# A mamba block with experts on one core: the first half's norm and expert choice run in the scan, dispatch rows by DMA

## The edit

The tokens' columns are reordered (`PAIRS`): the first half of the scan's columns is now the first two images of each of the two groups of four, in both directions, so that the first half of the tokens is complete after the third of the scan's four phases. (The backward direction runs its first half in units 32 to 47.) For this half the output projection, the norm, the logits and the choice run in units 52 to 62 of the scan. The expert loop takes all 16 experts for the first half of the tokens, and then all 16 for the second; projection, norm and choice of the second half are placed between its first 13 steps. The dispatch is no longer split and spread by matmul: it is turned, copied to SBUF, stored to a DRAM buffer as 32 rows, and each expert's two rows are read back by DMA to 64 partitions each, into a ring of four. Late experts' weights are loaded during the scan, those of the last eight up-projections at its end. The pair's weights come from tanh instead of exp and a reciprocal.

```diff
-SHARE_AT, DISPATCH_AT = 3, 5
+PAIRS = (0, 2, 1, 3)
+DRING = 4
...
+        lw3 = uflat[:, 0:LATE * CH].rearrange("p (e n) -> p e n", e=LATE)
+        lw12 = uflat[:, LATE * CH:LATE * (2 * HID + CH)].rearrange("p (e n) -> p e n", e=LATE)
...
+        dd = late_xs[0:BH * NE, 0:HALF]
+        gb = arena[:, 4, :].rearrange("p (k n) -> p k n", k=2)
+        dring = arena[:, 6:8, :].rearrange("p a (k n) -> p (a k) n", k=2)
+
+        acc = xsb[:, :, :].rearrange("p b n -> p (b n)")
...
+        def place(b, t):
+
+            return (BH * (t // 4) + b) * BANK + (t % 4) * P
...
-            sp.wait_ge(s_y, 8)
+            sp.wait_ge(s_h, 2 * NS)
             for e in range(0, LATE, 4):
-                sp.dma_start(lw12[:, e:e + 4, :], w12[EARLY + e:EARLY + e + 4].rearrange("e p n -> p e n")).then_inc(s_lwt, 16)
-                sp.dma_start(lw3[:, e:e + 4, :], w3[EARLY + e:EARLY + e + 4].rearrange("e p n -> p e n")).then_inc(s_lwt, 16)
-            for hb in range(2):
-                sp.wait_ge(s_acc, 2 * NE - 1 + hb)
+                sp.dma_start(lw3[:, e:e + 4, :], w3[EARLY + e:EARLY + e + 4].rearrange("e p n -> p e n")).then_inc(s_lwt[0], 16)
+            for e in range(0, LATE, 4):
+                if e == 4:
+                    sp.wait_ge(s_h, UNITS)
+                sp.dma_start(lw12[:, e:e + 4, :], w12[EARLY + e:EARLY + e + 4].rearrange("e p n -> p e n")
+                             ).then_inc(s_lwt[0 if e == 0 else 1], 16)
+
+            sp.wait_ge(s_prod, UNITS)
+            for n in range(2 * NE):
+                q, e, k = n // NE, n % NE, n % DRING
+                if e == 0:
+                    sp.wait_ge(s_drow, 16 * (q + 1))
+                if n >= DRING:
+                    sp.wait_ge(s_gat, n - DRING + 1)
                 for b in range(BH):
-                    sp.dma_start(out_dst(out, b, hb),
-                                 acc[b * CH:(b + 1) * CH, hb * BANK:(hb + 1) * BANK].rearrange("p (l n) -> p l n", n=HW)
-                                 ).then_inc(s_out, 16)
+                    sp.dma_start(dring[b * CH:(b + 1) * CH, k, :], bass.AP(tensor=drows.tensor, offset=(b * NE + e) * HALF + q * BANK,
+                                                                           ap=[[0, CH], [1, BANK]])).then_inc(s_dbc[k], 16)
+                if n == NE + DRING:
+                    store(sp, 0)
+            store(sp, 1)
...
-            def add_out(n, q, first):
-                cols = slice(q * BANK, (q + 1) * BANK)
+            for n in range(2 * NE):
+                if n % NE == 0:
+                    pool.wait_ge(s_acc0, n // NE + 1)
                 pool.wait_ge(s_gat, n + 1)
-                if not first:
-                    pool.wait_ge(s_acc, n - 1)
-                nc.gpsimd.tensor_tensor(acc[:, cols], acc[:, cols], tmpB[:, cols], ALU.add).then_inc(s_acc, 1)
-
-            pool.wait_ge(s_acc0, 2)
-            for q in range(2):
-                add_out(q, q, True)
-            with pool.Fori(1, NE) as e:
-                for q in range(2):
-                    add_out(2 * e + q, q, False)
+                if n % NE:
+                    pool.wait_ge(s_acc, n)
+                nc.gpsimd.tensor_tensor(half_cols(acc, n // NE), half_cols(acc, n // NE), gb[:, n % 2, :], ALU.add).then_inc(s_acc, 1)
...
+            def dispatch_rows(h):
+
+                act.wait_ge(s_dT, h + 1)
+                nc.scalar.copy(half_cols(dd, h), PB[0:BH * NE, 0:BANK]).then_inc(s_dsb, 1)
+                act.wait_ge(s_dsb, h + 1)
+                act.dma_start(bass.AP(tensor=drows.tensor, offset=h * BANK, ap=[[HALF, BH * NE], [1, BANK]]), half_cols(dd, h)
+                              ).then_inc(s_drow, 16)
+
             act.wait_ge(s_pads, 4)
             for m in range(UNITS):
                 ph, s = m // NS, m % NS
+                if m == 52:
+                    copy_out_proj(0)
+                elif m == 53:
+                    copy_out_proj(1)
+                elif m == 55:
+                    copy_base(0)
+                    square(0)
+                elif m == 58:
+                    root(0)
+                elif m == 59:
+                    copy_xf(0)
+                elif m == 61:
...
+                    copy_logits(0)
...
+            gap_tanh(0)
+            silu(0)
+            dispatch_rows(0)
+            for i in range(1, 2 * NE):
+                silu(i)
+                if i == 5:
+                    square(1)
+                elif i == 6:
+                    copy_base(1)
+                    root(1)
+                elif i == 8:
+                    copy_xf(1)
+                elif i == 9:
+                    copy_logits(1)
+                elif i == 12:
+                    gap_tanh(1)
+                elif i == 13:
+                    dispatch_rows(1)
...
+                if m == 52:
+                    out_proj_tiles(0)
+                    pe.wait_ge(s_og, 1)
+                elif m == 53:
+                    out_proj_tiles(1)
+                    pe.wait_ge(s_og, 2)
+                elif m == 55:
+                    turn_base(0)
+                    pe.wait_ge(s_acc0, 1)
+                elif m == 59:
+                    turn_xf(0)
+                    pe.wait_ge(s_xfsb, 1)
+                elif m == 61:
+                    logits(0)
+                    pe.wait_ge(s_lgs, 1)
...
+            def out_proj_tiles(i):
+
+                for t in (2 * i, 2 * i + 1):
+                    for b in range(BH):
+                        g = (t % 4) * BH + b
+                        for d in range(2):
+                            if d == 1:
+                                pe.wait_ge(s_y, 5 + t // 4 * 2 + (b if t >= 4 else 1))
+                            last = nc.tensor.matmul(PB[:, g * CH:(g + 1) * CH], zs[:, d, place(b, t):place(b, t) + P], outT[:, d, :],
+                                                    start=(d == 0), stop=(d == 1), skip_group_check=True)
+                last.then_inc(s_o, 1)
...
-                    last = nc.tensor.matmul(PB[b * CH:(b + 1) * CH, q * BANK:(q + 1) * BANK], sele[:, BH * e + b, :],
...
+            def first_factor(n):
+                if n:
+                    pe.wait_ge(s_sil, n)
+                factors(PA[:, 0:HALF], weights(n)[0][:, 0:HID], n // NE, s_h1)
+
+            def second_factor(n):
+                if n:
+                    pe.wait_ge(s_hid, n)
+                factors(PA[:, HALF:2 * HALF], weights(n)[0][:, HID:2 * HID], n // NE, s_h2)
+
+            def down(n):
+                k = n % 2
+                pe.wait_ge(s_hid, n + 1)
+                if n >= 2:
+                    pe.wait_ge(s_gat, n - 1)
+                for b in range(BH):
+                    last = nc.tensor.matmul(PB[b * CH:(b + 1) * CH, HALF + k * BANK:HALF + (k + 1) * BANK], weights(n)[1],
+                                            hid[:, k, b * BANK:(b + 1) * BANK], start=True, stop=True, skip_group_check=True)
+                last.then_inc(s_w3, 1)
+
             pe.wait_ge(s_ewt, 32 * EARLY)
-            for n in range(2 * EARLY):
-                if n >= 2:
-                    pe.wait_ge(s_sil, n - 1)
-                factors(PA[:, early_half(n)], ew12[:, n // 2, 0:HID], n % 2, s_h1)
-                if n == DISPATCH_AT:
-
-                    pe.wait_ge(s_disp, 1)
-                    for t in range(TILES):
-                        last = nc.tensor.transpose(PB[0:BCR, t * P:(t + 1) * P], d3[:, t].rearrange("p a r -> p (a r)"), ident)
-                    last.then_inc(s_dT, 1)
-
-            def first_factor(n, q, w):
-                pe.wait_ge(s_sil, n)
-                factors(PA[:, 0:HALF], w[:, 0:HID], q, s_h1)
-
-            def second_factor(n, q, w):
-                if isinstance(n, int) and n == 0:
-                    pe.wait_ge(s_sil, 2 * EARLY - 1)
-                else:
-                    pe.wait_ge(s_hid, n)
-                factors(PA[:, HALF:2 * HALF], w[:, HID:2 * HID], q, s_h2)
-
-            def spread(e, q):
-
-                if e:
-                    pe.wait_ge(s_dsb, 2 * e + (q - 1))
-                for b in range(BH):
-                    last = nc.tensor.matmul(PB[b * CH:(b + 1) * CH, q * BANK:(q + 1) * BANK], sele[:, BH * e + b, :],
-                                            dsp[:, q * BANK:(q + 1) * BANK], start=True, stop=True, skip_group_check=True)
-                last.then_inc(s_db, 1)
-
-            def down(e, q, w):
-
-                if not isinstance(e, int) or e:
-                    pe.wait_ge(s_gat, 2 * e + (q - 1))
-                pe.wait_ge(s_hid, 2 * e + (q + 1))
-                for b in range(BH):
-                    last = nc.tensor.matmul(PB[b * CH:(b + 1) * CH, HALF + q * BANK:HALF + (q + 1) * BANK], w,
-                                            hid[:, q, b * BANK:(b + 1) * BANK], start=True, stop=True, skip_group_check=True)
-                last.then_inc(s_w3, 1)
-
-            def early_expert(e):
-                second_factor(2 * e, 0, ew12[:, e, :])
-                if e:
```

(217 more changed lines are left out.)

181 lines of the change are left out of this document (56 added, 125 removed).

## The computation

```python
# x: (8 images, 64 channels, 16, 16); 2048 tokens of 64 channels
x = x + conv_gates(group_norm(x))               # three gates, mixed by a softmax
t = tokens(x)
xn = layer_norm(layer_norm(t)) * gamma + beta   # D_MODEL 64
for d in (forward, backward):                   # mamba, D_INNER 128, D_STATE 16
    xs, z = split(xn @ in_w[d]);  xs = silu(causal_conv(xs))
    dt, B, C = ...                              # projections of xs
    h = scan(exp(dt * A), dt * B * xs)          # along the 256 tokens of an image, for each of 16 states
    y[d] = (sum_s(h * C) + xs * D) * silu(z)
t = t + layer_norm(t) + y[0] @ out_w[0] + y[1] @ out_w[1]
f = layer_norm(t)
p, idx = top_k(softmax(f @ gate_w + gate_b), 2);  p = p / sum(p)
dispatch = sum(one_hot(idx, 16) * p)            # (tokens, 16 experts)
out = t + sum_e dispatch[:, e] * ((silu(f @ w1[e]) * (f @ w2[e])) @ w3[e])   # all 16 computed, hidden 128
```

## Where the time went without the edit

| | |
|---|---|
| time, median of 3 runs | 455.56 us (452.4 to 458.05) |
| time of the profiled execution | 455.03 us |
| its span | 453.2 us |
| TensorE busy in the span | 367.0 us (81%) |
| VectorE busy | 332.7 us (73%) |
| ScalarE busy | 260.4 us (57%) |
| GpSimd busy | 250.8 us (55%) |
| granted TensorE clock, mean | 0.949 of full |

### One profiled run, no edit

One profiled execution on the slowest core, in us unless ns is written; L12 is line 12 of the kernel. 1 busy time (PEld: TensorE's weight loads), 2 busy tenths in 40 slices (PEclk: granted clock), 3 DMA queues, 4 the chain that ended last, 5 costly groups with the idle time before them and its releaser, 6 DMA issues.

```text
span 453.2 us, 4616 instructions
## 1 busy us (share of the span) xinstructions
PE 367.0 (81%) x1538; PEld 156.6 (35%) x1538; DVE 332.7 (73%) x325; ACT 260.4 (57%) x302; POOL 250.8 (55%) x135
## 2 busy tenths in 40 slices
PE   1587998177978788978877778888987899999994
PEld 0555732022323332333333223333742223333331
DVE  2867507269899988889999897999666766556553
ACT  1427337976666765767667665776049334554552
POOL 2300001048898979799898987997300253443443
PEclk9959799779799998899999999999999999999999
DMA  9300001000000000000000000000240000000002
GB/s 177 98 2 1 1 0 46 23 0 1 0 0 0 1 1 0 1 1 1 0 0 0 0 1 0 0 0 3 60 115 0 0 1 0 0 1 0 1 0 46
DMA packets 11492, 6.64 MB, mean 15 GB/s; under 512 B 7104, under 2 KB 11200, under 8 KB 11472
## 3 DMA queue, kind: packets, MB, share of 16 engines
q1 hardware_dynamic: 8800, 5.11, 4.5%
q10 hardware_dynamic: 2672, 1.26, 1.5%
HBM read 5.06 MB, written 0.52 MB: 12 GB/s over the span
## 4 chain that ended last, share of the span: by engine, by line
PE 40%; POOL 21%; DVE 19%; ACT 10%; issue 7%; DMA 1%; DVEq 0%; SPq 0%; POOLq 0%; ACTq 0%
POOL arena L334 17%; PE PA L842 12%; DVE arena L1148 9%; PE PB L769 7%; PE PB L883 5%; POOL xnT L345 3%; PE PB L873 2%; DVE dt L1241 2%; ACT xnT L520 2%; PE PA L689 2%; PE PB L689 2%; PE PA L654 2%; PE PB L674 1%; PE PB L762 1%; PE PA L794 1%
## 5 line engine op out<-in xcount | busy, mean ns | idle before, releaser
L334 POOL TENSOR_TENSOR arena<-arena 128x1024 f32<-128x1024 f32 x64 | 155.5, 2440 | 27.6 <-DVE arena L1148 16.7
L769 PE MATMUL PB<-arena,cst 128*128 128x512 f32 x252 | 124.5, 617 | 22.7 <-POOL arena L334 22.7
L1148 DVE TENSOR_TENSOR_SCAN arena<-arena,PA 128x1024 f32<-128x1024 f32 x44 | 100.6, 2287 | 8.0 <-ACT arena L507 5.9
L359 POOL TENSOR_TENSOR xnT<-xnT,tmpB 128x512 f32<-128x512 f32 x32 | 40.6, 1270 | 86.8 <-DVE tmpB L1249 86.8
L512 ACT COPY arena<-PB 128x1024 f32<-128x1024 f32 x64 | 64.7, 1010 | 41.2 <-POOL arena L334 24.5
L769 PEld LDWEIGHTS PB<-arena,cst 128*128 128x128 f32 x252 | 47.2, 194 | 71.7 <-issue 33.4
L1143 DVE TENSOR_TENSOR PA<-u,PA 128x1024 f32<-128x1024 f32 x44 | 53.5, 1215 | 16.8 <-PE PA L752 16.8
L345 POOL TENSOR_TENSOR xnT<-u,xnT 128x1024 f32<-128x1024 f32 x20 | 47.2, 2359 | 16.3 <-ACT xnT L520 16.3
L1241 DVE TENSOR_TENSOR dt<-dt,PA 128x1024 f32<-128x1024 f32 x24 | 29.3, 1221 | 31.1 <-ACT dt L576 31.1
L762 PE MATMUL PB<-bc,sel 96*128 96x512 bf16 x128 | 39.3, 389 | 15.2 <-ACT xnT L520 14.1
L507 ACT ACTIVATE arena<-dt,Aneg 128x1020 f32<-128x1020 f32 x44 | 50.6, 1150 | 0.0
(11 more groups left out here) (225 smaller groups left out, 394.2 us busy)
## 6 DMA issues: line engine op xcount, KB each, us to landing
u<-in_w SPq DMA_DIRECT2D x3, 512.0 KB, 4.9
arena<-in_kband ACTq DMA_DIRECT2D x2, 272.0 KB, 7.3
xsb<-in_x SPq DMA_DIRECT2D x2, 256.0 KB, 4.9
row<-in_rows SPq DMA_DIRECT2D x1, 512.0 KB, 6.0
early_w<-in_w SPq DMA_DIRECT2D x4, 128.0 KB, 4.9
out<-xnT SPq DMA_DIRECT2D x4, 128.0 KB, 2.4
wp<-in_wpack ACTq DMA_DIRECT2D x1, 388.0 KB, 8.7
bc<-v SPq DMA_DIRECT2D x12, 32.0 KB, 1.9
```

Of the source, the lines that this page charges most:

```text
L334: nc.gpsimd.tensor_tensor(prod[:, k, :], hst[:, k, :], csb[:, k, :], ALU.mult).then_inc(s_prod, 1)
L359: nc.gpsimd.tensor_tensor(acc[:, cols], acc[:, cols], tmpB[:, cols], ALU.add).then_inc(s_acc, 1)
L769: last = nc.tensor.matmul(PB[:, HALF + q * BANK:HALF + (q + 1) * BANK], ident, prod[:, k, q * BANK:(q + 1) * BANK], start=False, stop=stop ...
L1148: nc.vector.tensor_tensor_scan(scan_order(hst[:, k, :], d), scan_order(decay, d), scan_order(slot, d), 0.0, ALU.mult, ALU.add).then_inc(s_ ...
```

## Measured

New time over old: 1.0514, so slower.

The change makes the kernel slower: 478.67 us (median of 4 runs, 477.98 to 480.4) against 455.66 us in the same comparison, a ratio of 1.0514 with a 95% interval of 1.0459 to 1.0569. The forecast was 441 us, 430 to 453.

A forecast was written before the change was run, and what follows sets the result against it. A 27.3 us serial chain follows the scan, then TensorE paces the expert steps. Forecast: scan end 329 us, then 9.5, 86 (31 steps of 2.78), about 7 and 7.5 us tail: 439 us span, 441 us time, range 430 to 453.

The forecast's parts named there:

- a scan that ends 9 us later: End of the last scan: moved operations beyond the slack, with stalls for ScalarE and TensorE, put it 9 us later, at 329 us.
- the moved half is about 18 small VectorE operations of 0.3 to 0.7 us: In the scan: the half of the serial chain moved there is about 18 VectorE operations, an estimated 10 us.
- an estimated 10 us, of which the slack takes about 3: In the scan, VectorE busy 45.76 of 50 us: the moved operations take 10 us, about 3 of it absorbed by slack.
- The stalls for ScalarE and TensorE: In the scan: stalls counted, without a size of their own, within the 9 us by which the scan ends later.
- about 7 us for the second half's matmuls and for VectorE bursts: In the expert loop: 7 us for the second half's matmuls and VectorE bursts exceeding the 0.86 us of slack per step.
- The gain per step: In the expert loop: removing the 0.34 us dispatch spread from TensorE cuts each step from 3.12 to 2.78 us.
- The way to the other side that I named: In the scan: each of six inserts holds VectorE 3 us more, every engine waiting in order for one half bank; about 458 us.
- an estimated 9.5: After the scan: 9.5 us for dispatch, its turn, the DRAM store and first row read back, overlapped by a first expert step.

## Afterwards

### Why the prediction was wrong

The direction was wrong: I forecast 441 us, faster by 3%, and the kernel took 478.67 us, slower by 5.1%, and outside the range. The forecast was a scan that ends 9 us later and, from there to the end of the span, 110 us. The last part of the scan, from unit 51 of 64 (counted from 0) on, came out 24.0 us longer, and the rest at 135.0 us.

**The main cause is that VectorE's moved operations wait for GpSimd.** In the scan GpSimd runs 2.35 us products that read SBUF, and they start right when a scan ends, which is just where the change puts VectorE's small operations. Operations with two SBUF inputs, and small tensor_scalars, that were issued while such a product ran took until the product ended: 2.04 instead of 0.29 us, 2.78 instead of 0.69 us, 1.84 instead of 0.17 us. With GpSimd's instructions cut to 8 columns from the scan's unit 52 on (the rest of these sums left out) in both kernels, every one of them was back at the short time, and the distance between the kernels fell from 23.0 to 4.9 us (one run of each cut kernel). The scan's part of it fell by 11.4 us; the rest lies in the step after the scan (the first product for the dispatch, 2.40 instead of 0.29 us) and in the expert loop, where GpSimd's additions last 1.27 us and widen six small operations by 5 us. With the first half's chain put behind the scan, where GpSimd is idle, the same operations took 0.17, 0.29 and 0.69 us too, with nothing of GpSimd's work left out.

The Trainium skill says the same (SBUF — State Buffer, "Who interferes with whom"): VectorE's second read port is GpSimd's, so an instruction with two SBUF inputs contends with a GpSimd instruction that reads SBUF; the one issued first holds the shared ports for the whole of it and the other blocks, while reductions do not contend. The trace agrees, by the durations: 2.04 us for the comparison, 0.28 us for the reduction in the midst of the same product, and once the other way round, a product of 2.72 us (288.62 us) instead of 2.35, issued while VectorE's first addition of the moved chain ran.

**The step that failed first** was that "the moved half is about 18 small VectorE operations of 0.3 to 0.7 us", "an estimated 10 us, of which the slack takes about 3". The durations were those of operations that ran with GpSimd idle, and they were right for that case: with GpSimd cut, the 25 operations before the end of the scan took 8.2 us. Beside whole GpSimd products they took 19.9 us. The slack was read from a stretch in the middle of the scan; in the stretch to which the work moved VectorE was busy for 39.74 of 41.47 us and GpSimd for 35.00. The multiplications and scans of the 64 units read one operand from PSUM; most of the moved operations read SBUF alone. The stalls for ScalarE and TensorE were mis-sized as well: the 9 us leave 2 us for them, and they took 4.1. The scans of units 52 and 53 start 5.0 and 4.7 us after the ones before, because ScalarE waits for TensorE's output projection and copies it before it computes the next decay; from unit 51 to unit 53 that is 4.1 us more than before. With GpSimd cut in both kernels the stretch was still 12.6 us longer, about the 8.2 and the 4.1 together: the slack took next to nothing.

**The second step that failed** was "about 7 us for the second half's matmuls and for VectorE bursts". The first twelve steps took 64.3 us, 29 us more than at the steady 2.93 us. I had weighed busy times against slack, but these are waits in order: TensorE's queue had each turn of the second half before the next expert's matmuls, and VectorE reaches the operation that feeds it only after the weighting of the same step. TensorE stood 3.24, 6.37 and 4.92 us before three of these turns. With these four insertions one step later, and nothing else changed, twelve steps took 52.0 us and the ratio fell from 1.0514 to 1.0208. With GpSimd cut alone they took 57.2 us, and with both 45.3 us, 10 us over the steady pace. The clock belongs to this: after the waits of 3.24, 6.37 and 4.92 us the up-projections took 3.79, 3.29 and 3.25 us instead of 1.99, 4.4 us in these three groups alone, with a granted clock of 0.50 to 0.59 around them. I had taken all steps at full clock. How much the clock costs by itself was not tried apart from the waits.

**The gain per step was half of what I said.** Removing the spread of the dispatch from TensorE was to save 0.34 us a step. The step went from 3.12 to 2.93 us, not to 2.78; that is 4.7 us over 31 steps. In the chain of waits the spread had 0.34 us and the down-projection behind it 0.86 us, and 1.01 us without the spread. In the timelines, from start to start, the spread had 0.24 us and the down-projection 0.96 and then 1.01 us. So most of the difference is that the two overlapped, and the spread had held TensorE for less than the 0.34 us. Why the last 0.05 us remain was not tried.

**The way to the other side that I named** (every one of six inserts holds VectorE for 3 us more, since all engines wait in order for the same half bank) had the right place and, by accident, about the right size for the scan: 9 + 18 = 27 us, and 24.0 us came. But its reason was waiting in order, of which the trace shows 4.1 us at units 52 and 53; 11.4 us were the waits for GpSimd. It left the expert loop out, so even it gave no more than 458 us.

What was right: the rows by DMA cost nothing that the trace of the change shows. They land in a median of 3.0 us and VectorE's waits in the loop are for TensorE and ScalarE. The first weighting ended 11.6 us after the last scan, against an estimated 9.5; the difference is the one collision of 2.1 us, for with GpSimd cut it ended 9.5 us after it (and there it waited 0.72 us for its row). With GpSimd cut and the turns later the kernel took 447.38 us, 0.9812 (0.9743 to 0.9880) of the whole kernel before, and 6.2 us less than the one run of the kernel before with the same cut. So the idea has a gain where both losses are gone, of about 6 us by that one run. Of the two, only the later turns are a gain that a kernel can have as it stands, since GpSimd's share was left out there, not moved; and with the later turns alone the kernel is still 2.1% slower than before.

Where the gain went can also be read from one more kernel: with the first half's chain taken out of the scan and put behind it, it took 477.67 us, a ratio of 1.0427 (1.0366 to 1.0488), whose interval overlaps that of the change. The scan was 24.0 us shorter and the exposed chain 19.3 us longer.

### What to carry to other kernels

Before work is moved into a stretch, look at what runs there beside it and where its operands lie: an operation of 0.3 us with two SBUF inputs costs up to the length of GpSimd's running instruction, 2.35 us here, and it costs that each time such an instruction has just begun. A place right behind the event that also releases GpSimd is the worst one. What did not wait here: the scan's own products with one operand in PSUM (1.21 us beside the same GpSimd products), reductions, and small operations issued after GpSimd's instruction had ended (0.17 us). Moving the small operations to such places was not tried.

In an engine's queue an inserted instruction is only free if its input is ready when the queue gets there. It can pay to put it a step later than the first place where it could be ready; here one step for four insertions was worth 12 us.

### What was not expected of the hardware

A tensor_scalar on 8 columns (the one behind the variance) waits for GpSimd as a two-input operation does: 1.84 us instead of 0.17. Its neighbours with one input, the reciprocal (0.18 us while a product ran) and the reductions, do not wait.

After a wait of 3.24 us on TensorE and one turn of 1.12 us, the next eight matmuls took 3.79 instead of 1.99 us, with a granted clock of 0.50 over the turn and these matmuls; and in the kernel with the first half behind the scan, in which TensorE was busy for 12.84 of 25 us just behind the scan, the granted clock of that stretch was 0.62.
